# Five graph layers: both graphs' context products from high and low parts, and four smaller edits

## The diff under test

Both graphs' context products take the split form: graph 1 gets its own high and low parts of the masked delta (one more ScalarE copy, one more VectorE subtraction) and of its two sides (two more of each). The row products' scale moves into the operand hT, so the softmax bias needs no multiplication. The low part of the rows is formed from PSUM instead of from hT. The sum for the denominator is taken for both graphs in one instruction. The row mean of the residual rows moves from VectorE to GpSimd.

```diff
@@ TensorE
-                    if g == 1:
-                        pe.wait_ge(dT_ready, n + 1)
-                        pe.wait_ge(sides_ready, 2 * n + 2)
-                        nc.tensor.matmul(dst, dT[g][:, 0, :], h_left[g], start=True, stop=False)
-                        nc.tensor.matmul(dst, dT[g][:, 1, :], h_right[g], start=False, stop=True).then_inc(ctx_in_psum, 1)
-                        return
...
+                    pe.wait_ge(dT_lo_ready, n + 1)
+                    pe.wait_ge(dT_hi_ready, n + 1)
+                    pe.wait_ge(sides_hi_ready, 2 * n + 2)
+                    pe.wait_ge(sides_lo_ready, 2 * n + 2)
+                    d, h_of = {"hi": dT_hi[g], "lo": dT_lo[g]}, {"hi": side_hi[g], "lo": side_lo[g]}
                     steps = [(a, b, x) for x in range(2) for a, b in (("hi", "hi"), ("hi", "lo"), ("lo", "hi"))]
@@ ScalarE
-                    hold(act, hT_lo_ready, 2 * J)
                     src = RING_BANKS[2 + g][:, 0:D].rearrange("p (c q) -> p c q", c=C)
-                    nc.scalar.activation(hT[:, :, g * N:(g + 1) * N], src, ACT.Copy).then_inc(hT_ready, 1)
+                    nc.scalar.activation(hT[:, :, g * N:(g + 1) * N], src, ACT.Copy,
+                                         scale=SCALE_GCN ** 0.5).then_inc(hT_ready, 1)
...
-                    act.wait_ge(u_bias_ready, n + 1)
+                    act.wait_ge(u_nmax_ready, n + 1)
                     hold(act, delta_ready, n - 1)
-                    hold(act, den_ready, n - 1)
-                    nc.scalar.activation(u_exp[g][:, :], U_BANKS[g][:, 0:N], ACT.Exp, bias=u_bias[g][:, 0:1],
-                                         scale=SCALE_GCN, accum_out=u_sum[g][:, 0:1]).then_inc(u_exp_ready, 1)
+                    hold(act, den_ready, I)
+                    nc.scalar.activation(u_exp[g][:, :], U_BANKS[g][:, 0:N], ACT.Exp, bias=u_nmax[g][:, 0:1],
+                                         accum_out=u_sum[:, g:g + 1]).then_inc(u_exp_ready, 1)
...
-                        side_high(I, 0)
-                        side_high(I, 1)
+                        side_high(I, 0, 0)
+                        side_high(I, 0, 1)
                         copy_self(I, 0)
                         if resid:
                             square_rows(cph, ci, 0)
-                        delta_high(I)
+                        delta_high(I, 0)
+                        delta_high(I, 1)
...
+                        side_high(I, 1, 0)
+                        side_high(I, 1, 1)
                         copy_self(I, 1)
@@ VectorE
-                nc.vector.tensor_scalar(z_bias[g][:, :], z_sum[g][:, :], -float(D) ** -1.5, None, ALU.mult)
-                nc.vector.tensor_scalar(z_negmean[g][:, :], z_sum[g][:, :], -1.0 / D, None,
-                                        ALU.mult).then_inc(z_negmean_ready, 1)
+                nc.vector.tensor_scalar(z_bias[g][:, :], z_sum[g][:, :], -float(D) ** -1.5, None,
+                                        ALU.mult).then_inc(z_bias_ready, 1)
...
-                    nc.vector.tensor_tensor(xT_lo[:, :, cols], hT[:, :, cols], xT_hi[:, :, cols].bitcast(FP32),
-                                            ALU.subtract).then_inc(hT_lo_ready, 1)
+                    nc.vector.tensor_tensor(xT_lo[:, :, cols], RING_BANKS[2 + g][:, 0:D].rearrange("p (c q) -> p c q", c=C),
+                                            xT_hi[:, :, cols].bitcast(FP32), ALU.subtract).then_inc(hT_lo_ready, 1)
...
                         max_u(I, 0)
-                        bias_u(I, 0)
                         max_u(I, 1)
-                        bias_u(I, 1)
...
                         delta_diagonal(I, 1)
+                        delta_den(I)
...
-                        side_low(I, 0)
+                        side_low(I, 0, 0)
                         if resid:
                             relu_and_residual(cph, ci, o, 1)
-                        delta_low(I)
-                        side_low(I, 1)
+                        delta_low(I, 0)
+                        side_low(I, 0, 1)
+                        delta_low(I, 1)
                         if resid:
                             row_negmean(cph, ci, 1)
                         add_self_bias(I, 0)
                         copy_side(I, 1, 0)
                         split_weights(p + 1, split_here(i))
                         copy_side(I, 1, 1)
+                        side_low(I, 1, 0)
+                        side_low(I, 1, 1)
                         add_self_bias(I, 1)
@@ GpSimd
+                pool.wait_ge(z_bias_ready, n + 1)
+                hold(pool, z_shift_ready, n - 1)
+                nc.gpsimd.tensor_tensor(z_negmean[g][:, :], z_sum[g][:, :], minus_share[:, :], ALU.mult).then_inc(z_negmean_ready, 1)
                 pool.wait_ge(z_squares_ready, n + 1)
```

More of the change, by code:

```diff
@@ L102, in build @@
         ln_eps = sb("ln_eps", [128, 1])
+        minus_share = sb("minus_share", [128, 1])
         x_in = [sb(f"x_in{s}", [128, 2, D]) for s in range(2)]
@@ L135, in build @@
         u_nmax = [sb(f"u_nmax{g}", [128, 1]) for g in range(2)]
-        u_bias = [sb(f"u_bias{g}", [128, 1]) for g in range(2)]
         u_exp = [sb(f"u_exp{g}", [128, N]) for g in range(2)]
-        u_sum = [sb(f"u_sum{g}", [128, 1]) for g in range(2)]
+        u_sum = sb("u_sum", [128, 2])
         delta = [sb(f"delta{g}", [128, N]) for g in range(2)]
-        d_sum = [sb(f"d_sum{g}", [128, 1]) for g in range(2)]
+        d_sum = sb("d_sum", [128, 2])
         d_on_diag = [sb(f"d_on_diag{g}", [128, N]) for g in range(2)]
@@ L148, in build @@
         dT = [sb(f"dT{g}", [128, 2, N]) for g in range(2)]
[L150 to L153, removed]
+        dT_hi = [sb(f"dT_hi{g}", [128, 2, N], FP32R) for g in range(2)]
+        dT_lo = [sb(f"dT_lo{g}", [128, 2, N], FP32R) for g in range(2)]
+        side_hi = [sb(f"side_hi{g}", [128, 2, D], FP32R) for g in range(2)]
+        side_lo = [sb(f"side_lo{g}", [128, 2, D], FP32R) for g in range(2)]
         room = [[t[g][:, :, :, :].rearrange("p r m q -> p (r m q)")[:, n * D:(n + 1) * D] for t in (score, prob) for n in range(4)]
@@ L217, in build @@
         hT_ready, hT_hi_ready, hT_lo_ready = sem("hT_ready"), sem("hT_hi_ready"), sem("hT_lo_ready")
-        u_in_psum, u_nmax_ready, u_bias_ready, u_exp_ready = sem("u_in_psum"), sem("u_nmax_ready"), sem("u_bias_ready"), sem("u_exp_ready")
+        u_in_psum, u_nmax_ready, u_exp_ready = sem("u_in_psum"), sem("u_nmax_ready"), sem("u_exp_ready")
         delta_ready, diag_ready, den_ready, d_eps_ready = sem("delta_ready"), sem("diag_ready"), sem("den_ready"), sem("d_eps_ready")
@@ L229, in build @@
         ctx_in_psum, c_sum_ready, c_var_ready = sem("ctx_in_psum"), sem("c_sum_ready"), sem("c_var_ready")
-        z_negmean_ready, z_squares_ready, z_var_ready = sem("z_negmean_ready"), sem("z_squares_ready"), sem("z_var_ready")
+        z_bias_ready, z_squares_ready, z_var_ready = sem("z_bias_ready"), sem("z_squares_ready"), sem("z_var_ready")
+        z_negmean_ready = sem("z_negmean_ready")
         z_rstd_ready, z_shift_ready = sem("z_rstd_ready"), sem("z_shift_ready")
@@ L234, in build @@
         c_gain_ready, c_out_ready = sem("c_gain_ready"), sem("c_out_ready")
-        CONSTS = 7
+        CONSTS = 8
         B_LEFT, B_RIGHT, GAIN, SHIFT, B_SELF = range(5)
@@ L684, in square_rows @@
             def square_rows(ph, i, g):
-                act.wait_ge(z_negmean_ready, 2 * (i + PAIRS * (ph["k"] - 1)) + g + 1)
+                act.wait_ge(z_bias_ready, 2 * (i + PAIRS * (ph["k"] - 1)) + g + 1)
                 nc.scalar.activation(squares[g], y[g][:, :], ACT.Square, bias=z_bias[g][:, 0:1], scale=float(D) ** -0.5,
@@ L846, in copy_self, with side_high, delta_high @@
                                          scale=d_diag[g][:, 0:1]).then_inc(self_ready, 1)
[L848 to L854, removed]
+                def side_high(I, g, x):
+                    act.wait_ge(sides_ready, 4 * I + 2 * g + x + 1)
+                    nc.scalar.activation(side_hi[g][:, x, :], (h_left[g], h_right[g])[x], ACT.Copy).then_inc(sides_hi_ready, 1)
+                def delta_high(I, g):
+                    act.wait_ge(dT_ready, 2 * I + g + 1)
+                    nc.scalar.activation(dT_hi[g][:, :, :], dT[g][:, :, :], ACT.Copy).then_inc(dT_hi_ready, 1)
                 def relu(cph, i, g):
@@ L1221, in relu_and_residual @@
                 dve.wait_ge(result_ready, 2 * (i - 1 + PAIRS * ph["p"]) + g + 1)
+                hold(dve, z_negmean_ready, 2 * (i - 1 + PAIRS * (ph["k"] - 1)) + g + 1)
                 nc.vector.scalar_tensor_tensor(y[g][:, :], c_out[g], 0.0, x_res[s][:, g, :],
@@ L1247, in max_u @@
                     dve.wait_ge(u_in_psum, n + 1)
+                    hold(dve, u_exp_ready, n - 1)
                     nc.vector.tensor_reduce(u_nmax[g][:, :], U_BANKS[g][:, 0:N], AX.X, ALU.max,
                                             negate=True).then_inc(u_nmax_ready, 1)
[L1251 to L1256, removed]
                 def make_delta(i, I, s, g):
```

(30 more changed lines are left out.)

## What the kernel has to compute

```python
u = jnp.einsum('bid,bjd->bij', h, h) / temper
a = jax.nn.softmax(u, axis=-1)
delta = a * adjacency_matrix
attn = delta / (jnp.sum(delta, axis=-1, keepdims=True) + 1e-10)
hl = h @ wl.T + b_l
hs = h @ ws.T + b_s
hr = h @ wr.T + b_r
diag_a = jnp.diagonal(attn, axis1=1, axis2=2)
ctx = jnp.einsum('bij,bjd->bid', attn * upper, hl) + diag_a[..., None] * hs + jnp.einsum('bij,bjd->bid', attn * lower, hr)
mean = ctx.mean(-1, keepdims=True)
var = ctx.var(-1, keepdims=True)
o = (ctx - mean) / jnp.sqrt(var + LN_EPS) * g + beta
return (jax.nn.relu(o), None)
```

## Where the time went without the edit

| what | value |
|---|---|
| time, median of 3 (lowest to highest) | 2654.33 us (2653.92 to 2654.80) |
| profiled execution: time / span | 2653.23 / 2651.5 us |
| busy over the span: PE, DVE, ACT, POOL | 97%, 84%, 65%, 26% |
| 620 to 1060 us, first convolution: PE, DVE, ACT busy | 435.86, 354.96, 212.29 us of 440 |
| 1080 to 1505 us, second convolution: PE, DVE, ACT busy | 423.97, 373.49, 253.02 us of 425 |
| 2160 to 2640 us, third convolution: PE, DVE, ACT busy | 469.21, 416.02, 277.27 us of 480 |
| granted TensorE clock, mean | 0.990 |

### Profiler output for the unedited kernel

One profiled execution on the slowest core, in us unless ns is written; L12 is line 12 of the kernel. 1 busy time (PEld: TensorE's weight loads), 2 busy tenths in 40 slices (PEclk: granted clock), 3 DMA queues, 4 the chain that ended last, 5 costly groups with the idle time before them and its releaser, 6 DMA issues. The chain is left out here.

```text
span 2651.5 us, 76004 instructions
## 1 busy us (share of the span) xinstructions
PE 2574.8 (97%) x21504; PEld 2411.4 (91%) x21504; DVE 2229.5 (84%) x8810; ACT 1733.3 (65%) x6051; POOL 691.2 (26%) x1451
## 2 busy tenths in 40 slices
PE   7999999988999999999999989999999989999998
PEld 6899999977999999999999989999999979999998
DVE  5888888887877788888888878888888887888888
ACT  5788888875444444555655667777777765555655
POOL 0000000000111111233333324334434432333333
PEclk9999999998999999999999999999999999999999
DMA  3222222223212222333223231121122122233222
GB/s 117 80 75 64 79 76 71 71 75 96 69 61 69 63 67 64 122 99 99 90 88 99 88 98 60 59 79 59 59 76 63 59 64 89 85 98 99 90 88 78
DMA packets 177943, 211.02 MB, mean 80 GB/s; under 512 B 13776, under 2 KB 177872, under 8 KB 177872
## 3 DMA queue, kind: packets, MB, share of 16 engines
q1 hardware_dynamic: 177872, 210.16, 25.7%
HBM read 147.20 MB, written 62.91 MB: 79 GB/s over the span
## 5 line engine op out<-in xcount | busy, mean ns | idle before, releaser
L750 ACT ACTIVATE prob<-score,neg_max 128x128 f32<-128x128 f32 x1536 | 595.8, 392 | 83.1 <-DVE neg_max L1019 83.0
L603 PE MATMUL bank<-w_hi,xT_hi 128*128 128x384 f32 x1728 | 600.6, 348 | 6.3 <-issue 6.3
L603 PE MATMUL bank<-w_hi,xT_lo 128*128 128x384 f32 x1728 | 584.2, 338 | 0.0
L603 PE MATMUL bank<-w_lo,xT_hi 128*128 128x384 f32 x1728 | 584.0, 338 | 0.0
L407 PE MATMUL bank<-xT_hi,w_hi 128*128 128x256 f32 x1152 | 337.9, 293 | 29.3 <-DVE xT_lo L975 22.6
L603 PEld LDWEIGHTS bank<-w_hi,xT_hi 128*128 128x128 f32 x1728 | 326.3, 189 | 6.8 <-issue 6.8
L407 PE MATMUL bank<-xT_hi,w_lo 128*128 128x256 f32 x1152 | 326.7, 284 | 0.0
L603 PEld LDWEIGHTS bank<-w_lo,xT_hi 128*128 128x128 f32 x1728 | 326.6, 189 | 0.0
L407 PE MATMUL bank<-xT_lo,w_hi 128*128 128x256 f32 x1152 | 326.5, 283 | 0.0
L603 PEld LDWEIGHTS bank<-w_hi,xT_lo 128*128 128x128 f32 x1728 | 325.6, 188 | 0.0
L750 ACT ACTIVATION_READ_ACCUMULATOR prob<-score,neg_max 128x1 f32 x1536 | 293.5, 191 | 0.0
(11 more groups left out here) (128 smaller groups left out, 6587.1 us busy)
## 6 DMA issues: line engine op xcount, KB each, us to landing
between<-y_out SPq DMA_DIRECT2D x256, 192.0 KB, 1.9
x_in<-between SPq DMA_DIRECT2D x128, 384.0 KB, 3.9
x_res<-between SPq DMA_DIRECT2D x96, 384.0 KB, 3.4
adj_in<-in_adj SPq DMA_DIRECT2D x160, 128.0 KB, 3.1
x_in<-in_x SPq DMA_DIRECT2D x32, 384.0 KB, 4.1
x_res<-in_x SPq DMA_DIRECT2D x32, 384.0 KB, 3.4
out_dram<-y_out SPq DMA_DIRECT2D x64, 192.0 KB, 1.9
w_raw<-in_L_gnn_Wq SPq DMA_DIRECT2D x2, 576.0 KB, 6.1
```

The costliest lines, as they stand in the source:

```text
L603: last = nc.tensor.matmul(dst, xT[a][:, c, g * N:(g + 1) * N], w[b][:, weight, c, :], start=x == 0, stop=x == len(steps) - 1)
L750: last = nc.scalar.activation(prob[g][:, r, m, :], score[g][:, r, m, :], ACT.Exp, bias=neg_max[g][:, hd:hd + 1], scale=-1.0, accum_out=p_s ...
```

## Expected

The prediction took a loop through ScalarE and VectorE to set the 62 steps with closing rows: plus 53 us there, minus 8.5 us in the other 34, sum plus 45 us, 2699 us, range 2672 to 2716.

## Measured

Change in run time: +1.8%.

| | before | after |
|---|---|---|
| time, median (lowest to highest), same chip | 2654.12 us (2651.91 to 2654.80) | 2702.70 us (2700.59 to 2703.25) |
| ratio, 95% interval | | 1.0183 [1.0165, 1.0201] |
| span of the profiled execution | 2651.5 us | 2701.0 us |
| busy PE, DVE, ACT, POOL | 97%, 84%, 65%, 26% | 96%, 86%, 68%, 28% |

The kernel is slower by 48.6 us, 3.7 us over the forecast 2699. To see where, I take the start of graph 0's context sum on VectorE in every step; its distance from one step to the next is the length of a step.

The account below looks back on a forecast made before the run.

Parts of the forecast that it names:

- That TensorE would stop setting the step: In the 62 steps closing a residual row, the loop of ScalarE and VectorE, not TensorE, sets the step.
- The loop at 14.73 us: From graph 1's context sum through side copies, high parts, self copy and normalising to the next sum: closes at 14.73 us.
- The excess per step, 0.86 us: Steps with closing rows take 0.86 us more than the 13.87 us before; times 62 is 53 us.
- The gain of TensorE, 0.25 us where it stays the limit: Graph 1's split context products save TensorE 0.25 us a step; the 34 steps without closing rows keep it, minus 8.5 us.
- The small edits: Three removed small operations pay about 0.2 us on VectorE; row mean on GpSimd and low parts from PSUM off the loop.
- Strongest other side: Waiting placed in the loop is absorbed, TensorE still sets every step, 2631 us; chance of faster by over 0.2%: 0.09.

## Review

### Why the prediction was right in its cause, and less so in its terms

The forecast was 2699 us, the time 2702.7. The main cause of the loss is one loop through ScalarE and VectorE: graph 1's two high parts of the sides stand ahead of the self copy in ScalarE's list, and with them everything behind it up to the next step's context sum, squares and exponentials. One kernel does all the added work on both engines and forms graph 1's context by two fp32 products; it takes 2709.4 us, and with those two copies alone left out it took 2659.4. With all work kept and only the two normalised-row instructions moved within ScalarE's list, it took 2650.8 against 2702.7. VectorE's low part of graph 1's masked delta stands in the same loop: with VectorE's three low parts left out in place of the two copies, 2709.4 became 2680.2.

- **That TensorE would stop setting the step: right.** Before, the chain of waits in a step of the third convolution is TensorE from end to end; after, it is VectorE and ScalarE alone. In the second convolution TensorE's busy time fell from 350.00 to 337.69 of 350 us. The Trainium skill, "PSUM — Partial Sum Buffer", section "Engine vs sequencer instructions", says that ScalarE, VectorE and GpSimd queues are strict FIFO. By that rule a copy that waits holds all behind it, and the trace agrees: the self copy, ready when TensorE has ended its projection near 1302.1 (the last product starts at 1301.73 and takes 0.34), starts at 1303.21 only, behind two high parts that start at 1302.32.
- **The loop at 14.73 us: right, 14.77 measured.** From graph 1's context sum at 1292.32 the side copies start 9.42 us into the loop (1301.74; 9.40 by the forecast's terms) and the self copy 10.89 (1303.21; 10.86 forecast). The 3.87 us from self copy to context sum came back to the hundredth, and two ScalarE copies of 0.53 us took 0.89 us together.
- **The excess per step, 0.86 us: mis-sized, 0.77 measured.** The forecast took the step before as 13.87 us, which is the distance of one pair of VectorE's rows (its row maxima at 1297.58 and 1311.45). TensorE's own step is 14.00 us, seen over 27 steps; VectorE's rows swing by 0.1 around it. Over 62 steps that is 48 us and not 53.
- **The gain of TensorE, 0.25 us where it stays the limit: right for the split.** A step of the first convolution went from 14.00 to 13.71. With the split alone it is 13.76 and with the small edits alone 13.95, so 0.24 is the products' and 0.05 the small edits'. Six split products at 0.175 us each in place of two fp32 ones at 0.65 is what the split gives. The Trainium skill, "FP8 and Floating Point Precision", section "TensorE Precision Notes", has true FP32 as 4 passes through the array. If a split product takes one pass, an fp32 product would cost near four of them, and the rows agree: 0.65 over 0.175 is 3.7.
- **What was left out: the ends of stages.** Outside the steady steps the profiled span grew by 13.3 us, in attention, in the first and last steps of each convolution and at the changes of stage. Some 3 of it go with four more steps with closing rows. Another 5.1 lie ahead of the first convolution's steady steps, and there the kernel with the small edits and no split is 3.9 us late as well, in one profiled execution of each; the mean granted TensorE clock from 620 to 660 us was 0.99 of full speed before, 0.92 after and 0.93 in that kernel. So this part comes without the split too, and what causes it is open. That the sum came within 3.7 us is partly luck: the ends and the mis-sized excess cancel (53 and 0 forecast, 44 in 58 steady steps and 13 measured).
- **The small edits: right in size, loosely put.** The prediction took three removed small VectorE operations as worth 0.2 us in the loop, and called the row mean's move to GpSimd off the loop; as work on GpSimd it is, but the place that it leaves on VectorE is two of those three. With the split alone and none of the small edits the step is 15.00 us against 14.77, and the kernel takes 2711.9 us: 0.23 us a step, and 9 us in all where 62 such steps would make 14. In the kernel without the split they are worth nothing that shows (2653.0 against 2653.8).
- **Strongest other side, that ScalarE keeps up and the kernel ends at 2631: did not happen.** Even with the normalised rows moved, the kernel took 2650.8, 3 us under the kernel before.

What stays open: why the two parts of the added work cost 6 and 27 us alone and 56 together is told only by the slack argument (before, the self copy waited 0.47 us for TensorE), which no run tests by itself. The 13.3 us outside the steady steps are located only in part.

### What to carry to other kernels

A swap of work from the limiting engine to two that have time left is priced by where the new instructions stand in those engines' lists, and not by their busy shares: ScalarE was 60% busy in the second convolution, and two copies on it, 0.89 us a step, cost 50 us. Follow the loop from a step's last product back to the same one a step later, through every engine's order, and compare its length with the limiting engine's step; take that step's length over many steps and not from one pair of rows. Instructions that only produce output belong into the engine's idle time ahead of a wait, or behind what the next step needs.

### What the runs showed of the hardware that was not expected

The 27 products of graph 1's projection took 4.85 us on TensorE before (1004.16 to 1009.01) and 4.79 after (1311.79 to 1316.58, in the second convolution; the first has the same), while graph 0's took 4.77 before (999.26 to 1004.03): the same instructions on the same shapes. The kernel with the small edits and no split has 4.79 too (1006.89 to 1011.68), and the one with the split and no small edits 4.86 (1001.76 to 1006.62), so it goes with one of the small edits; which one was not tried. It accounts for the 0.05 us by which the small edits alone shorten TensorE's step, 14.00 to 13.95.
